# Moving a tile's gate projections ahead of the down sums, with an earlier weight scale, split loads and a split last block

**Trace summary.** The page is one execution under the profiler, slowest core; times in us unless marked ns, Lnnn a source line. Parts: engine busy times, 40 slices in busy tenths (PEclk is TensorE's granted clock), DMA queues, the critical chain, the costliest instruction groups (busy, mean ns, idle before and its releaser), DMA issues.

```text
span 209.2 us, 3139 instructions
## 1 busy us (share of the span) xinstructions
PE 197.8 (95%) x1230; PEld 123.5 (59%) x1230; DVE 131.0 (63%) x183; ACT 139.8 (67%) x131; POOL 139.7 (67%) x131
## 2 busy tenths in 40 slices
PE   5879999998899996999999999999999999999993
PEld 4656754445567942444489944444689744446892
DVE  2987999999938579459994297654082215280032
ACT  2278999876937929993987745966979067639100
POOL 1569569999999799896889704694980025656500
PEclk9999999999799999999999999999999999999998
DMA  5795463836190327300720388001901310000023
GB/s 198 234 344 181 94 208 75 229 62 131 34 170 11 109 91 144 59 0 0 150 54 0 117 120 168 0 0 20 183 0 50 106 48 0 0 0 3 0 99 102
DMA packets 39929, 18.81 MB, mean 90 GB/s; under 512 B 29654, under 2 KB 39660, under 8 KB 39916
## 3 DMA queue, kind: packets, MB, share of 16 engines
q1 hardware_dynamic: 39600, 18.35, 35.1%
q10 hardware_dynamic: 316, 0.27, 0.4%
HBM read 7.09 MB, written 4.19 MB: 54 GB/s over the span
## 4 chain that ended last, share of the span: by engine, by line
PE 59%; POOL 19%; DVE 8%; issue 6%; ACT 4%; DMA 2%; ACTq 0%; SPq 0%; POOLq 0%; DVEq 0%
PE slot L647 19%; PE slot L549 19%; PE slot L633 17%; POOL g_lo L360 9%; POOL zn L317 4%; PE slot L641 3%; DVE keep L817 2%; POOL rows L332 2%; DMA rows<-in_L_attn_X_dram 2%; POOL rsqrts L304 1%; PE slot L561 1%; DVE zn L741 1%; DVE x_lo L765 1%; POOL gate L347 1%; ACT gelu L484 1%
## 5 line engine op out<-in xcount | busy, mean ns | idle before, releaser
L360 POOL TENSOR_TENSOR g_lo<-gelu,g_hi 128x1024 f16<-128x1024 f32 x32 | 75.3, 2376 | 40.9 <-ACT g_hi L464 40.9
L484 ACT ACTIVATE gelu<-slot,par 128x1024 f32<-128x1024 f32 x32 | 35.5, 1112 | 30.5 <-PE slot L633 28.4
L633 PE MATMUL slot<-x_hi,w1T 128*128 128x512 f16 x128 | 38.1, 379 | 1.7 <-ACT gelu L484 1.7
L633 PE MATMUL slot<-x_lo,w1T 128*128 128x512 f16 x128 | 38.1, 379 | 0.0
L647 PE MATMUL slot<-w2T,g_lo 128*128 128x256 f16 x256 | 33.2, 273 | 0.0
L464 ACT CAST g_hi<-gelu 128x1024 f16<-128x1024 f32 x32 | 32.8, 1039 | 0.0
L647 PE MATMUL slot<-w2T,g_hi 128*128 128x256 f16 x256 | 30.8, 282 | 2.1 <-ACT g_hi L464 2.1
L850 DVE TENSOR_TENSOR rows<-slot,rows 128x512 f32<-128x512 f32 x16 | 11.0, 691 | 32.1 <-PE slot L641 32.1
L647 PEld LDWEIGHTS slot<-w2T,g_hi 128*128 128x128 f16 x256 | 25.6, 101 | 7.4 <-ACT g_hi L464 2.9
L647 PEld LDWEIGHTS slot<-w2T,g_lo 128*128 128x128 f16 x256 | 25.1, 98 | 2.8
L549 PE MATMUL slot<-z_lo,w_hi 128*128 128x512 f16 x88 | 22.6, 379 | 0.0
(11 more groups left out here) (90 smaller groups left out, 254.8 us busy)
## 6 DMA issues: line engine op xcount, KB each, us to landing
out_dram<-rows SPq DMA_DIRECT2D x16, 256.0 KB, 2.1
rows<-in_L_attn_X_dram SPq DMA_DIRECT2D x3, 1024.0 KB, 5.6
rows<-in_L_attn_X_dram SPq DMA_DIRECT2D x4, 256.0 KB, 4.0
g_hi<-in_L_ffn_W_dram SPq DMA_DIRECT2D x1, 1024.0 KB, 6.0
gate<-in_L_ffn_W_dram SPq DMA_DIRECT2D x1, 1024.0 KB, 8.5
gelu<-in_L_attn_Wa_dram ACTq DMA_DIRECT2D x1, 256.0 KB, 4.0
gelu<-in_L_attn_Wb_dram SPq DMA_DIRECT2D x1, 256.0 KB, 6.3
gelu<-in_L_attn_Wc_dram SPq DMA_DIRECT2D x1, 256.0 KB, 6.4
```

Source lines behind the costliest of these rows:

```text
L360: nc.gpsimd.tensor_tensor(g_lo[:, f, :], gelu[:, f % G_BUFFERS, :], g_hi[:, f, :], ALU.subtract).then_inc(g_lo_done, 1)
L484: nc.scalar.activation(gelu[:, f % G_BUFFERS, :], slot[f % 2][:], ACT.Gelu, bias=par[:, B1 + f:B1 + f + 1], scale=1.0 / ROW_SCALE).then_in ...
L633: mm = nc.tensor.matmul(dst[:, c], w1T[:, f, k, :], xs[:, half_subs(half), k, :], start=(k == 0 and n == 0), stop=(k == KB - 1 and n == 1))
```

**Starting point.**

| what | value |
|---|---|
| median of three runs | 210.55 us |
| profiled execution, its own time | 211.22 us |
| its span | 209.2 us |
| TensorE (PE) busy | 197.8 us, 95% |
| VectorE (DVE) busy | 131.0 us, 63% |
| ScalarE (ACT) busy | 139.8 us, 67% |
| GpSimd (POOL) busy | 139.7 us, 67% |
| granted clock of TensorE, mean | 0.989 |
| mean of one final addition of two blocks (L850) | 691 ns |
| start of the last final addition | 206.00 us |

**Task.**

```python
xn = layernorm(x)
# attention part, on xn
Z = layernorm(xn) * gamma + beta
A = sigmoid(Z @ Wa.T + ba)                  # gate
P = cumprod(A, axis=1)                      # decay
S = cumsum((Z @ Wb.T + bb) / (P + 1e-8), axis=1)
h = P * (h0 + S)
attn = (Z @ Wc.T + bc) * h + xn
# feed-forward part, on xn
scale = max(mean(abs(W)), 1e-8)
ternary(W) = clip(round(W / scale), -1, 1)
ffn = gelu(xn @ ternary(W1).T + b1) @ ternary(W2).T + b2
out = x + attn + ffn
```

**Change tried.** Seven things are changed together. Tile 1's gate projections stand ahead of all of tile 0's down sums. The mean of |W2| is taken earlier on TensorE, and VectorE works out the scale between the first two scans of the decay. Half of the first tile's pieces are loaded by ScalarE's queue. The second variance term is worked out from the variance alone. ScalarE makes z's hi rows for the next tile at f = 3 (tile 0) or f = 1 of the current tile, not after the gates. VectorE makes z's lo rows after the first scan of tiles 1 and 2, and x's lo rows after the second. The last block's sums of the last tile get a PSUM bank of their own, with an addition and a store of their own.

```diff
         def _(sp):
-            n = SUBS // PIECES
-            for i in range(PIECES):
...
+            for i in range(PIECES // 2):
+                load_piece(sp, i)
...
         def _(act):
+            for i in range(PIECES // 2, PIECES):
+                load_piece(act, i)
...
-                    if t == 0 and f == 4:
-                        high_z(1)
-                    if 1 <= t < TILES - 1 and f == 2:
+                    if t + 1 < TILES and f == (3 if t == 0 else 1):
+                        high_z(t + 1)
+                    if 1 <= t < TILES - 1 and f == 3:
                         high_x(t + 1)
...
-                if t + 2 < TILES:
-                    high_z(t + 2)
...
             turn_half(0, xn, x_turn_slot[0], x_turned)
+            pe.wait_ge(gate_done, 1)
+            average_magnitude(1, slot[0][:, HALF:HALF + 1])
...
+            pe.wait_ge(mean_floored, 2)
             sum_beta(slot[0][:, HALF + KB:HALF + NPROJ], KB, NPROJ)
-            average_magnitude(1, slot[0][:, HALF:HALF + 1])
...
-                if 1 <= t < TILES - 1:
+                if t < TILES - 1:
                     project_gates(t + 1)
...
-                if t == 0:
-                    project_gates(1)
...
+                    if last_block(t, (h + 1) * HSUBS - 1):
+                        pe.wait_ge(state_done, KB * TILES)
...
-                    if s % 2 == 1:
+                    if s % 2 == 1 or last_block(t, s + 1):
                         mm.then_inc(down_summed, 1)
...
-                dve.wait_ge(moments_done, 4 * g + 3)
-                nc.vector.scalar_tensor_tensor(with_eps[:, t, 1, c], with_eps[:, t, 0, c], LN_EPS, var[:, t, c],
-                                               ALU.mult, ALU.add).then_inc(moments_done, 1)
+                nc.vector.tensor_scalar(with_eps[:, t, 1, c], var[:, t, c], 1.0 + LN_EPS, LN_EPS * LN_EPS,
+                                        ALU.mult, ALU.add).then_inc(moments_done, 1)
...
+                if last_block(t, 2 * i + 1):
+                    for b in range(2):
+                        dve.wait_ge(down_summed, PAIRS * t + i + 1 + b)
+                        r = tile_rows(t, 2 * i + b, 1)
+                        nc.vector.tensor_tensor(r, block_sums(t, 2 * i + b), r, ALU.add).then_inc(out_done, 1)
...
             decay(0, 0)
+            scale(1, slot[0][:, HALF:HALF + 1])
             decay(0, 1)
...
-            scale(1, slot[0][:, HALF:HALF + 1])
...
                     first_norm(t + 1)
-                    low_z(t + 1)
                 if t >= 1:
                     term(t, 0)
                     advance(t, 0)
                     read(t, 0)
-                    if t + 1 < TILES:
-                        low_x(t + 1)
+                if t + 1 < TILES:
+                    low_z(t + 1)
                 term(t, 1)
                 advance(t, 1)
                 read(t, 1)
                 if t + 2 < TILES:
                     statistics(t + 2)
-                if t == 0:
-                    low_x(1)
-                elif t + 2 < TILES:
+                if t + 1 < TILES:
+                    low_x(t + 1)
+                if t >= 1 and t + 2 < TILES:
                     moments(t + 2, t + 3, SUBS * (t + 3))
```

More of the change, by code:

```diff
@@ L210, in tile_rows, with last_block, block_sums @@
             return rows[:, at:at + n * D]
+        def last_block(t, s):
+            return t == TILES - 1 and s == SUBS - 1
+        def block_sums(t, s):
+            return slot[2][:, 0:D] if last_block(t, s) else pair_sums(s // 2)[:, s % 2 * D:(s % 2 + 1) * D]
         def gate_slot(t, e):
@@ L221, in pair_sums, with load_piece @@
             return slot[i // 2][:, i % 2 * HALF:(i % 2 + 1) * HALF]
+        def load_piece(queue, i):
+            n = SUBS // PIECES
+            queue.dma_start(tile_rows(0, i * n, n).rearrange("p (s d) -> p s d", d=D),
+                            x_rows[:, 0, i * n:(i + 1) * n, :]).then_inc(piece_loaded[i], 16)
         @block.sync
         def _(sp):
-            n = SUBS // PIECES
-            for i in range(PIECES):
-                sp.dma_start(tile_rows(0, i * n, n).rearrange("p (s d) -> p s d", d=D),
-                             x_rows[:, 0, i * n:(i + 1) * n, :]).then_inc(piece_loaded[i], 16)
+            for i in range(PIECES // 2):
+                load_piece(sp, i)
             sp.wait_ge(piece_loaded[PIECES - 2], 16)
@@ L259, in turn_x_lo, with store @@
                 turn_x_part(t, x_lo_rows, x_lo, x_lo_made, x_lo_turned)
[L261 to L264, removed]
+            def store(t, s0, n, done):
+                sp.wait_ge(out_done, done)
+                sp.dma_start(out_rows[:, t, s0:s0 + n, :],
+                             tile_rows(t, s0, n).rearrange("p (s d) -> p s d", d=D)).then_inc(out_stored, 16)
             sp.wait_ge(proj_loaded[2], 16)
@@ L282, in _ @@
                 for i in range(PAIRS):
-                    store(t, i)
+                    if last_block(t, 2 * i + 1):
+                        store(t, 2 * i, 1, PAIRS * TILES)
+                        store(t, 2 * i + 1, 1, PAIRS * TILES + 1)
+                    else:
+                        store(t, 2 * i, 2, PAIRS * t + i + 1)
                 if t + 2 < TILES:
@@ L287, in _ @@
                     turn_x_lo(t + 2)
-            sp.wait_ge(out_stored, 16 * PAIRS * TILES)
+            sp.wait_ge(out_stored, 16 * (PAIRS * TILES + 1))
         @block.gpsimd
@@ L619, in up @@
                             pe.wait_ge(decay_done, KB)
-                            pe.wait_ge(mean_floored, 2)
                             pe.wait_ge(bias_ready, 2)
@@ L635, in up, with turn_mixed, down @@
                 mm.then_inc(up_summed, 1)
-            def turn_mixed(s):
+            def turn_mixed(t, s):
                 for e in range(KB):
-                    at = s % 2 * D + e * P
-                    mm = nc.tensor.matmul(pair_sums(s // 2)[:, at:at + P], state[:, e, s * P:(s + 1) * P], ident[:],
+                    mm = nc.tensor.matmul(block_sums(t, s)[:, e * P:(e + 1) * P], state[:, e, s * P:(s + 1) * P], ident[:],
                                           start=False, stop=(e == KB - 1), is_transpose=True, skip_group_check=True)
                 return mm
[L645 to L649, removed]
+            def down(t, s, f, g):
+                opens = g is g_hi and f == 0 and (s % 2 == 0 or last_block(t, s))
+                return nc.tensor.matmul(block_sums(t, s), g[:, f, s * P:(s + 1) * P], w2T[:, f, :], start=opens,
+                                        stop=False, skip_group_check=True)
             def project_in(t, e):
@@ L692, in _ @@
                         for s in range(h * HSUBS, (h + 1) * HSUBS):
-                            down(s, f, g_hi)
-                if t == 0:
-                    project_gates(1)
+                            down(t, s, f, g_hi)
                 pe.wait_ge(g_lo_done, FB * t + FB)
@@ L698, in _ @@
                     for f in range(FB):
-                        down(s, f, g_lo)
+                        down(t, s, f, g_lo)
                     if s == 0:
                         pe.wait_ge(mixed_done, KB * t + 2)
-                    mm = turn_mixed(s)
-                    if s % 2 == 1:
+                    mm = turn_mixed(t, s)
+                    if s % 2 == 1 or last_block(t, s + 1):
                         mm.then_inc(down_summed, 1)
@@ L846, in finish @@
             def finish(t, i):
+                dve.wait_ge(residual_done, SUBS * t + 2 * i + 2)
                 dve.wait_ge(down_summed, PAIRS * t + i + 1)
-                dve.wait_ge(residual_done, SUBS * t + 2 * i + 2)
-                r = tile_rows(t, 2 * i, 2)
-                nc.vector.tensor_tensor(r, pair_sums(i), r, ALU.add).then_inc(out_done, 1)
+                if last_block(t, 2 * i + 1):
+                    for b in range(2):
+                        dve.wait_ge(down_summed, PAIRS * t + i + 1 + b)
+                        r = tile_rows(t, 2 * i + b, 1)
+                        nc.vector.tensor_tensor(r, block_sums(t, 2 * i + b), r, ALU.add).then_inc(out_done, 1)
+                else:
+                    r = tile_rows(t, 2 * i, 2)
+                    nc.vector.tensor_tensor(r, pair_sums(i), r, ALU.add).then_inc(out_done, 1)
             dve.wait_ge(gamma_turned, 1)
```

**Outcome.** New time over old: 1.0169, so slower.

The changed kernel takes 214.47 us (median of four runs, 214.21 to 214.85); the kernel before took 210.62 us beside it. The ratio of the mean times is 1.0169, with a 95% interval of 1.0108 to 1.023: slower. In the runs made later beside the experiments the kernel before had a median of 211.23 us over 13 runs (210.13 to 212.35).

A forecast was written before the change was run, and what follows sets the result against it. TensorE, busy for 95% of the span, was taken as the bound; 1.7 + 0.5 + about half of 1.5 to 2 made about 3 us, from 210.55 to 207.5 us, range 205.2 to 209.8.

The forecast's parts named there:

- The step: Tile 0's gates: second norm some 2.5 us sooner, z_lo near 50.5 to 51 us, new wait about 2 us replacing 1.82.
- The split loads: At the start: X's pieces loaded by two queues, put at zero with the shorter variance, give or take 0.5 us.
- the other side: z_lo no sooner, 4.3 us wait, clock dip, start 1 us later: about 211.5 us; chance of over 1% slower 0.05.
- The dip: Tile 0, behind the new z_lo wait: whether the clock dips was open; if not, about 1.5 us won.
- The wait at tile 1's start: Early in tile 1: TensorE's 1.71 us wait for a gelu behind z's hi rows goes, counted as 1.7 us.
- the tail: End of the kernel: halved last addition and store, worth perhaps 0.5 us.
- The reading that tile 0's 36 hi sums lost some 1.6 us to the clock: Tile 0's hi down sums: 36 matmuls took 5.77 us, some 1.6 us more than the rate of 24 in 2.78 us.
- the low slice of the page before: Tile 0: the profile page's slice behind the g_hi waits and hi down sums, where the granted clock dips.

**Why the prediction was wrong.**

The forecast was 207.5 us, faster; the kernel took 214.47 us, slower by 1.7%.

**The main cause of the measured outcome** is the new place of tile 1's gates (the matmuls of its gate projections), which need z_lo, the lo part of tile 1's z. TensorE reaches them at about 52.1 us and stands still for 5.34 us until z_lo lands, and then runs the gates' first matmuls at a granted clock near half (0.54 from 57.5 to 60.7 us), so that 24 matmuls take 6.61 us instead of 5.18. These 6.8 us replace some 3.4 us that tile 0's hi down sums lost before (waits of 1.49 and 0.33 us, and 1.6 us at a low clock), a loss of 3.3 us in this stage; the late start, below, lost 3.1 us more in the profiled execution. With the gates alone put back behind the hi down sums the kernel took 207.26 us, 7.2 us less, of which 1.0 us was an earlier start in that execution.

**Where it was wrong: z_lo's arrival.** The step said that an earlier weight scale brings GpSimd's second norm some 2.5 us sooner and so z_lo to 50.5 or 51 us, for a wait of about 2 us. The first half holds: with gates and loads put back, the second norm ran 3.5 us earlier than before. The second half does not: z_lo's rows are written by VectorE after its own eight norms, and these took 9.30 us, not the 5.94 us of the kernel before. Before, the norms started 0.96 us behind GpSimd's second norm, and seven of the eight started beside its short instructions; now they start 1.70 us behind it, and when GpSimd comes to g_lo, its long instructions for the lo part of the gelu, three norms are still to start, not one. The timelines of POOL and DVE, first of the kernel before and then of the changed one, with one pair out of its g_lo and norms:

```profile
37.76 4.61 POOL L317 TENSOR_SCALAR zn<-rows,minus_mean,rsqrts 128x256 f32<-128x256 f32 x8
38.72 5.94 DVE L741 TENSOR_SCALAR xn<-rows,minus_mean,rsqrts 128x256 f32<-128x256 f32 x8
42.35 20.94 POOL L360 TENSOR_TENSOR g_lo<-gelu,g_hi 128x1024 f16<-128x1024 f32 x8
```

```profile
37.99 4.45 POOL L331 TENSOR_SCALAR zn<-rows,minus_mean,rsqrts 128x256 f32<-128x256 f32 x8
39.69 9.30 DVE L754 TENSOR_SCALAR xn<-rows,minus_mean,rsqrts 128x256 f32<-128x256 f32 x8
42.41 2.17 POOL L374 TENSOR_TENSOR g_lo<-gelu,g_hi 128x1024 f16<-128x1024 f32 x1
42.50 2.22 DVE L754 TENSOR_SCALAR xn<-rows,minus_mean,rsqrts 128x256 f32<-128x256 f32 x1
```

Beside the second norm one takes some 0.64 us; beside g_lo one takes up to 2.2 us, about as long as the g_lo. The 3.36 us by which the eight grew are about what the wait of 5.34 us exceeds the 2 us forecast; the late start moved TensorE's arrival at the gates along with z_lo and so is no part of that. With GpSimd held still until the rows were written, the norms took 3.83 us, the rows 2.29 instead of 4.21, and the kernel 208.05 us with the gates in their new place, 1.5 us of the gain being an earlier start in the profiled execution. The Trainium skill, "SBUF — State Buffer", section "SBUF: two separate sides", says of the port pair that GpSimd and VectorE share: "The shared pair is an **exclusive lock**, not a bandwidth split", held for a whole instruction by a GpSimd instruction or by one of VectorE in a two-port mode or with two inputs in SBUF. The trace agrees: the norm of 42.50 us, started 0.09 us behind a g_lo of 2.17 us, took 2.22 us. That the norms run in a two-port mode no run here shows; the lo rows have two inputs in SBUF.

**Where it was wrong: the start.** The split loads were put at zero, give or take 0.5 us. They cost 3.1 us in the profiled run (first up block at 32.67 instead of 29.58 us), and 1.6 and 2.1 us in two other kernels with the same loads (31.14 and 31.71 us). Gamma's load of 1 KB was issued behind two pieces of 256 KB on ScalarE's queue at 1.78 us, and TensorE saw it at 6.42 us; VectorE's first instruction needs it, and the statistics wait behind that. The timelines of PE and DVE before the change have the two at:

```profile
2.29 0.23 PE L574 MATMUL slot<-ident,gamma_rows 2*128 2x2 f32 x1 [2.29 <-DMA gamma_rows<-in_L_attn_gamma_dram]
3.57 0.76 DVE L717 BATCH_NORM_STATS2 bn<-rows 128x6 f32<-128x256 f32 x2 [0.85 <-DMA rows<-in_L_attn_X_dram]
```

In the changed kernel the statistics start at 6.77 us, right behind gamma's scaling, and wait for no piece of X. With gamma alone issued first, the first up block came at 29.29 us and the kernel took 212.98 us. The prediction had this path only in its sentence on the other side, at 1 us, about as much as gamma's issue itself moved (0.71 to 1.78 us). The Trainium skill, "DMA: Bandwidth & Descriptors", section "Queues, rings and completion order", has it that each DMA engine consumes a queue's descriptors in ring order. The trace agrees: gamma was seen at 6.42 us, and the two pieces issued ahead of it from 0.71 us on took 4.4 us to land (median).

**The other side had the right places, and sizes that were too small.** The prediction's way to a slower kernel named a wait of 4.3 us, a dip of the clock and 1 us of start, and 211.5 us, without what makes z_lo late. The wait was 5.34 us and the start 3.1 us. The dip was left open in the forecast and came: 1.4 us here, and 2.9 us where gamma was loaded first, behind a wait as long (5.36 us).

**What held.** The wait at tile 1's start (1.71 us) went, and that stage gained 1.9 us; the tail gained 0.6 us where 0.5 was forecast. With gates and loads both put back, the rest of the change made the kernel 205.04 us, a ratio of 0.9703 to the kernel before (0.9659 to 0.9748). The reading that tile 0's 36 hi sums lost some 1.6 us to the clock holds too: the stretch in which they ran before the change (length, busy time and instructions of PE, its weight loads, DVE, ACT and POOL, granted clock, share and rate of the DMA) has a granted clock of 0.70, so the low slice of the page before is the one from 52.3 to 57.5 us, and not the next:

```profile
53.90:59.60 5.70, 5.67 (x37) 4.45 (x38) 5.31 (x9) 5.14 (x4) 5.70 (x3) 0.70 0.50 95
```

The gains of the single parts that stayed in that kernel (the earlier scale, the moved hi and lo rows, the shorter variance, the split last block) were not run apart.

**What to carry to other kernels.**

Before work is moved forward in an engine's program, follow each of its inputs back to the engine that makes it last, and ask which neighbour will run beside that engine then: here freeing GpSimd early brought its long instructions onto three of VectorE's norms instead of one, and z_lo came no sooner. A duration read from a trace holds for the neighbour that it was measured beside. And a small load that gates an engine's first instruction is issued ahead of all large ones on its queue.

**What the runs showed of the hardware that was not expected.**

- One VectorE norm of 128x256 takes up to 2.2 us beside GpSimd's g_lo, some 0.64 us beside its norms of the same size, and 0.40 us with GpSimd still; one pass for the lo rows of 128x2048 takes 4.21 us beside g_lo and 2.29 us with GpSimd still.
- After waits of nearly the same length the half clock cost different amounts: 1.4 us behind 5.34 us, 2.9 us behind 5.36 us. The granted clock was 0.54 for 3.2 us (57.50 to 60.70) and for 6.4 us (54.10 to 60.50). Before the change waits of 1.49 and 0.33 us were followed by a slow stretch (0.70 from 53.90 to 59.60 us), and one of 1.71 us was not (1.00 from 81.30 to 84.00 us).
- A load of 1 KB behind 512 KB on the same queue was seen by TensorE 4.6 us after its issue (1.78 to 6.42 us), and 4.1 us after it in two other kernels with the same loads (5.89 and 5.93 us); first on the queue it took 2.0 us (0.72 to 2.69 us).
